# Row maxima enter the attention scores as a broadcast stationary operand instead of through diagonal matrices

**Profiler page.** How to read it: one execution, slowest core, us unless ns; L and a number is a source line. 1 busy time by engine, 2 the same in 40 slices (tenths; PEclk the granted TensorE clock), 3 DMA queues, 4 the chain that set the end, 5 groups by cost and what they waited for, 6 DMA issues and landing times.

```text
span 3176.2 us, 44712 instructions
## 1 busy us (share of the span) xinstructions
PE 3003.0 (95%) x15376; PEld 1566.1 (49%) x15376; DVE 1969.1 (62%) x3474; ACT 993.8 (31%) x1782; POOL 772.0 (24%) x1193
## 2 busy tenths in 40 slices
PE   3799999999999769999999999999999999999999
PEld 3456666566566534444444444444444444444444
DVE  7666776776666556656555656655655665665565
ACT  3465656656555511111111111111111111111112
POOL 3254544444444211201111111110210210120110
PEclk8899999999999979999999999999999999999999
DMA  3333323232323220010010010010010010000002
GB/s 132 100 95 85 105 82 107 80 106 74 107 85 96 87 100 0 0 41 0 0 41 1 0 40 1 0 40 2 0 40 1 0 40 1 0 6 35 0 0 93
DMA packets 93150, 144.68 MB, mean 46 GB/s; under 512 B 6352, under 2 KB 54480, under 8 KB 92880
## 3 DMA queue, kind: packets, MB, share of 16 engines
q1 hardware_dynamic: 93008, 142.64, 14.6%
HBM read 100.67 MB, written 41.94 MB: 45 GB/s over the span
## 4 chain that ended last, share of the span: by engine, by line
PE 63%; issue 0%; DVE 0%; DVEq 0%; ACT 0%; ACTq 0%
PE bank L76 21%; PE bank L77 21%; PE bank L78 21%; DVE x_all L1307 0%; PE bank L1183 0%; DVEq L1090 0%; ACT yT L1210 0%; DVE acc L1233 0%; DVEq L1302 0%; DVEq L1307 0%; ACT silu_t L1195 0%; ACTq L1200 0%; DVEq L1304 0%; ACT L1193 0%; ACTq L1210 0%
## 5 line engine op out<-in xcount | busy, mean ns | idle before, releaser
L1220 DVE SCALAR_TENSOR_TENSOR mid<-bank,mid_scale,silu_t 128x512 f32<-128x512 f32 x512 | 384.1, 750 | 781.2 <-PE bank L78 781.2
L1191 ACT ACTIVATE silu_t<-bank,g_unscale 128x512 f32<-128x512 f32 x512 | 352.6, 689 | 1644.9 <-PE bank L78 1644.9
L743 DVE TENSOR_REDUCE row_max<-bank 128x1 f32<-128x128 f32 (+3 forms) x512 | 227.7, 485 | 300.9 <-PE bank L628 298.8
L76 PE MATMUL bank<-hT_hi,w_even 128*128 (+1 forms) x1024 | 390.2, 381 | 14.9 <-ACT silu_t L1195 8.3
L1225 DVE TENSOR_TENSOR mid_lo<-mid,mid_hi 128x512 f16<-128x512 f32 x512 | 384.1, 750 | 17.6
L77 PE MATMUL bank<-hT_lo,w_even 128*128 (+1 forms) x1024 | 390.2, 381 | 0.0
L78 PE MATMUL bank<-hT_hi,w_even 128*128 (+1 forms) x1024 | 390.1, 381 | 0.0
L76 PE MATMUL bank<-hT_hi,w_odd 128*128 (+1 forms) x1024 | 388.1, 379 | 0.0
L77 PE MATMUL bank<-hT_lo,w_odd 128*128 (+1 forms) x1024 | 388.1, 379 | 0.0
L78 PE MATMUL bank<-hT_hi,w_odd 128*128 (+1 forms) x1024 | 388.1, 379 | 0.0
L657 PE MATMUL bank<-p,v 128*128 128x512 f32 (+3 forms) x1024 | 310.8, 447 | 12.9 <-POOL p L1016 12.9
(11 more groups left out here) (175 smaller groups left out, 4726.6 us busy)
## 6 DMA issues: line engine op xcount, KB each, us to landing
rows<-qk_split SPq DMA_DIRECT2D x64, 512.0 KB, 3.0
w_even<-rows SPq DMA_DIRECT2D x128, 256.0 KB, 4.4
w_even<-rows SPq DMA_DIRECT2D x128, 128.0 KB, 2.6
w_f<-wg SPq DMA_DIRECT2D x10, 1024.0 KB, 5.0
w_f<-wu SPq DMA_DIRECT2D x10, 1024.0 KB, 7.1
w_f<-wd SPq DMA_DIRECT2D x10, 1024.0 KB, 9.6
x_all<-x SPq DMA_DIRECT2D x8, 512.0 KB, 9.0
x_t<-x SPq DMA_DIRECT2D x8, 512.0 KB, 5.9
```

The source lines that it names most:

```text
L76: nc.tensor.matmul(out, s[0], m[0], start=first, stop=False)
L743: nc.vector.tensor_reduce(row_max[:, h % 2, qt:qt + 1], bank[qt % 2][:, 0:(qt + 1) * P], AX.X, ALU.max).then_inc(max_done, 1)
L1191: nc.scalar.activation(silu_t[:, j % RING], g_bank[j % 2][:], ACT.Silu, scale=g_unscale[:, p:p + 1]).then_inc(silu_done, 1)
L1220: nc.vector.scalar_tensor_tensor(mid32[:, j % 2], u_bank[j % 2][:], mid_scale[:, p:p + 1], silu_t[:, j % RING], ALU.mult, ALU.mult).then_i ...
```

**Timings so far.**

| | before |
|---|---|
| time, median of 3 runs | 3183.36 us (3176.86 to 3187.63) |
| the profiled execution | 3177.96 us, span 3176.2 us |
| mean granted TensorE clock, share of full speed | 0.979 |
| TensorE busy / instructions | 3003.0 us (95%) / 15376 |
| VectorE busy / instructions | 1969.1 us (62%) / 3474 |
| ScalarE busy / instructions | 993.8 us (31%) / 1782 |
| GpSimd busy / instructions | 772.0 us (24%) / 1193 |
| TensorE busy, 240 to 370 us of the span | 124.67 of 130 us |
| VectorE busy, 240 to 370 us of the span | 90.83 of 130 us |

**Computes.**

```python
# x: (8, 512, 256); 16 heads of 64; 8 experts of width 1024
h = _layernorm(x) * (1 + ca) + sa
# attention of h
qkv = jnp.einsum('bsh,hf->bsf', x, wqkv).reshape(b, s, 3, H, D)
q, k, v = (qkv[:, :, 0], qkv[:, :, 1], qkv[:, :, 2])
q = rope_alternate(q, pos); k = rope_alternate(k, pos)
q = q / jnp.sqrt(jnp.float32(D))
logits = jnp.einsum('bqhd,bkhd->bhqk', q, k)
causal = jnp.where(jnp.tril(jnp.ones((s, s), dtype=bool))[None, None], 0.0, NEG_INF)
probs = jax.nn.softmax(logits + causal, axis=-1)
ctx = jnp.einsum('bhqk,bkhd->bqhd', probs, v).reshape(b, s, H * D)
attn = jnp.einsum('bsf,fh->bsh', ctx, wo)
x = x + ga * attn
h = _layernorm(x) * (1 + cb) + sb
# experts: acc += (silu(h @ wg) * (h @ wu)) @ wd
x = x + gb * acc
```

**Modification.** The diagonals and ScalarE's part go. VectorE instead turns the four maxima of a head into float16 (`cap`, on 128x4). The maximum column of a query tile is then read as a stationary operand with its one element repeated 128 times, against the constant moving matrix `neg_unit`, a diagonal of -MAX_UNIT. A moving operand of one diagonal covers one query tile, so the transposed scores of a head take ten such matmuls of 128 columns (4 + 3 + 2 + 1) where there were four of 512, 384, 256 and 128.

```diff
@@ -197,10 +197,9 @@
         cos_t = sb(attn, "cos_t", [P, S])
         sin_t = sb(attn, "sin_t", [P, S])
         max_mask = sb(attn, "max_mask", [P, P], F16)
-        neg_ident = sb(attn, "neg_ident", [P, P])
+        neg_unit = sb(attn, "neg_unit", [P, P], F16)
         ident_unit = sb(attn, "ident_unit", [P, P], F16)
         ident16 = sb(attn, "ident16", [P, P], F16)
-        ones15 = sb(attn, "ones15", [P, P], F16)
 
 
 
...
@@ -264,9 +263,9 @@
                     link(nc.gpsimd.memset(ident16[:], 0.0))
                     link(nc.gpsimd.affine_select(out=ident16[:], in_=ident16[:], pattern=[[-1, P]],
                                                  compare_op=ALU.not_equal, fill=1.0, base=0, channel_multiplier=1))
-                    link(nc.gpsimd.memset(neg_ident[:], 0.0))
-                    link(nc.gpsimd.affine_select(out=neg_ident[:], in_=neg_ident[:], pattern=[[-1, P]],
-                                                 compare_op=ALU.not_equal, fill=-1.0 / MAX_UNIT, base=0, channel_multiplier=1))
+                    link(nc.gpsimd.memset(neg_unit[:], 0.0))
+                    link(nc.gpsimd.affine_select(out=neg_unit[:], in_=neg_unit[:], pattern=[[-1, P]],
+                                                 compare_op=ALU.not_equal, fill=-MAX_UNIT, base=0, channel_multiplier=1))
                     link(nc.gpsimd.memset(ident_unit[:], 0.0))
                     link(nc.gpsimd.affine_select(out=ident_unit[:], in_=ident_unit[:], pattern=[[-1, P]],
                                                  compare_op=ALU.not_equal, fill=MAX_UNIT, base=0, channel_multiplier=1))
...
@@ -275,7 +274,6 @@
                     link(nc.gpsimd.affine_select(out=max_mask[:], in_=max_mask[:],
                                                  pattern=[[-1, P]], compare_op=ALU.is_ge, fill=MASKED,
                                                  base=0, channel_multiplier=1))
-                    link(nc.gpsimd.memset(ones15[:], MAX_UNIT))
                     link(nc.gpsimd.memset(neg_half[:], -0.5))
 
                     pool.wait_ge(var_done, 1)
...
@@ -464,7 +462,7 @@
             spare = sb(st, "spare", [P, 2, 2], F16)
             spare32 = sb(st, "spare32", [P, 2])
             row_max = sb(st, "row_max", [P, 2, TT])
-            neg_max = sb(st, "neg_max", [P, 2, S], F16)
+            row_cap = sb(st, "row_cap", [P, 2, TT], F16)
             p32 = sb(st, "p32", [P, 2, PW])
             recip = sb(st, "recip", [P, S])
             ctx32 = sb(st, "ctx32", [P, S])
...
@@ -638,10 +636,12 @@
                         if kt < 3:
                             ready(pe, exp_done, 3 * (hh - 1) + kt + 1)
                         if kt == 0:
-                            pe.wait_ge(diag_done, hh + 1)
+                            pe.wait_ge(cap_done, hh + 1)
                         nc.tensor.matmul(to, k_stack[:, par, i, rows], q_stack[:, par, i, 0, kt * P:], start=True, stop=False)
                         nc.tensor.matmul(to, k_stack[:, par, i, rows], q_stack[:, par, i, 1, kt * P:], start=False, stop=False)
-                        last = nc.tensor.matmul(to, ones15[:], neg_max[:, h % 2, kt * P:], start=False, stop=True)
+                        for qt in range(kt, TT):
+                            cap = row_cap[:, h % 2, qt:qt + 1].to_broadcast([P, P])
+                            last = nc.tensor.matmul(to[:, (qt - kt) * P:(qt - kt + 1) * P], cap, neg_unit[:], start=False, stop=qt == TT - 1)
                         if kt != 2:
                             last.then_inc(st_full, 1)
 
...
@@ -743,6 +743,13 @@
                             nc.vector.tensor_reduce(row_max[:, h % 2, qt:qt + 1], bank[qt % 2][:, 0:(qt + 1) * P], AX.X,
                                                     ALU.max).then_inc(max_done, 1)
 
+                    def cap(b, h):
+
+                        hh = H * b + h
+                        dve.wait_ge(max_done, TT * hh + TT)
+                        nc.vector.tensor_scalar(row_cap[:, h % 2, :], row_max[:, h % 2, :], 1.0 / MAX_UNIT, None,
+                                                ALU.mult).then_inc(cap_done, 1)
+
                     def rotate(b, n, what, t, banks=pair):
 
                         dve.wait_ge(pair_full, t + 1)
...
@@ -875,6 +882,7 @@
                                 rotate(b, g + 2, K, turn(b, h - 1))
                             if more:
                                 maxima(b, h + 1, (2, 3))
+                                cap(b, h + 1)
                             if not first or h >= 1:
                                 finish_context(*before(b, h))
                                 split_context(*before(b, h))
...
@@ -917,6 +925,7 @@
                     rotated_lo(0, 1, Q)
                     rotate_sum(1, K, 4)
                     maxima(0, 0, range(TT))
+                    cap(0, 0)
                     batch(0, True)
                     with dve.Fori(1, B - 1) as b:
                         batch(b, False)
...
@@ -943,15 +952,6 @@
                             nc.scalar.activation(p32[:, h % 2, to:to + w], bank[bk][:, 0:w], ACT.Exp,
                                                  scale=logit_scale[:]).then_inc(exp_done, 1)
 
-                    def diagonals(b, h):
-
-                        hh = H * b + h
-                        act.wait_ge(max_done, TT * hh + TT)
-                        for qt in range(TT):
-                            last = nc.scalar.activation(neg_max[:, h % 2, qt * P:(qt + 1) * P], neg_ident[:], ACT.Copy,
-                                                        scale=row_max[:, h % 2, qt:qt + 1])
-                        last.then_inc(diag_done, 1)
-
                     def reciprocals(b, h):
 
                         hh = H * b + h
...
@@ -973,8 +973,6 @@
                             exponents(b, h)
                             if not first or h >= 1:
                                 reciprocals(*before(b, h))
-                            if not last or h + 1 < H:
-                                diagonals(b, h + 1)
                             if last and g + 2 >= G:
                                 pass
                             elif h % HG == 2:
...
@@ -989,7 +987,6 @@
                     rotated_hi(0, 0, K)
                     rotated_hi(0, 1, Q)
                     rotated_hi(0, 1, K)
-                    diagonals(0, 0)
                     batch(0, True)
                     with act.Fori(1, B - 1) as b:
                         batch(b, False)
```

More of the change, by code:

```diff
@@ L476, in adaln_block_kernel @@
             names = """pair_full pair_free rope_sum rope_hi rope_lo q_stacked k_stacked v_ready
-                s_full max_done diag_done st_full exp_done mask_done pv_full recip_done ctx_done
+                s_full max_done cap_done st_full exp_done mask_done pv_full recip_done ctx_done
                 ctx_part ctx_split x_loaded x1_done x1_stored bn_done2 agg_done var_done2 rstd_done2 xhat_done2
@@ L480, in adaln_block_kernel @@
             (pair_full, pair_free, rope_sum, rope_hi, rope_lo, q_stacked, k_stacked, v_ready,
-             s_full, max_done, diag_done, st_full, exp_done, mask_done, pv_full, recip_done, ctx_done,
+             s_full, max_done, cap_done, st_full, exp_done, mask_done, pv_full, recip_done, ctx_done,
              ctx_part, ctx_split, x_loaded, x1_done, x1_stored, bn_done, agg_done, var_done, rstd_done, xhat_done,
```

**After the run.** New time over old: 1.0025, so close to no change.

The changed kernel takes 3190.07 us (3184.25 to 3196.64) against 3183.35 us (3176.86 to 3187.63), 13 runs each. The ratio is 1.0025, 95% interval 1.0016 to 1.0035: it is slower by 0.25%, where 3165 us was forecast. The profiled execution took 3184.25 us, its span is 3182.5 us and its mean granted TensorE clock 0.980.

The account below looks back on a forecast made before the run. The prediction took TensorE to bound the attention stretch. Its terms, -19 (stalls) + 5 (longer waits) - 5 (clock kept) = -19 us, gave about 3164 us; it predicted 3165 us, between 3146 and 3184.

Parts of the forecast that it names:

- TensorE's wait for the diagonals goes away: At the start of heads' transposed scores, stalls of about 1.06 us shrink to 0 to 0.2 us: 19 us in 21 places.
- What comes back is a longer wait next to the layer norm, 5 us: Where VectorE is busy with the next layer norm, an earlier start lengthens TensorE's wait for hT_lo (8.5 us): 5 us lost.
- Nothing else moves when ScalarE is relieved: In the attention heads, the 512 removed diagonal pieces were taken as ScalarE work otherwise off the path; no size given.
- VectorE's new operation runs in its idle time at 0.17 us: One VectorE operation on four columns per head, 128 times 0.17 us, adds 22 us, mostly in VectorE's idle time.
- Clock kept, 5 us: Behind the diagonal stall, 128-column matmuls last 0.31 us instead of 0.22; without the stall, 5 us of clock is kept.
- Ten matmuls with ten weight loads cost no more than four: In each head's transposed scores, six extra weight loads should hide; one column read 128 times costs no more than a plain load.
- The rival of 3220 us: In transposed scores, loads don't hide, pieces take 0.1 us not 0.055: 58 us more, near 3220; over 0.3% slower had 0.12.
- My sum of 19 us: Net gain forecast for the attention stretch: -19 for the stalls, +5 for longer waits, -5 for clock kept, making -19 us.

**Why the prediction was wrong.**

The main cause of the measured outcome is a collision between VectorE and GpSimd that the freed ScalarE set off. ScalarE, rid of the diagonals, makes the high halves of the rotated queries 0.8 us earlier. GpSimd's subtraction for the low halves (2.14 us) then starts 0.27 us ahead of VectorE's subtraction for `ctx_lo` (the low half of a context product), which takes 2.41 us instead of 0.69, 25 times in all and in every middle batch at the same four heads. With one wait added, so that GpSimd starts behind `ctx_lo`, the changed kernel took 3161.3 us instead of 3190.1. With the removed diagonals put back on ScalarE as idle work, it took 3161.6 us. Neither has a collision, so the collision is worth 29 us, about twice what the change gains without it.

ScalarE has the larger part in this, but not the whole. Counted from the head's first transposed-score matmul, GpSimd moved from 0.56 us behind to 0.24 us ahead, and `ctx_lo` in heads 3, 7 and 11 from 0.19 us ahead to 0.03 us behind, because VectorE makes the cap ahead of it. By these numbers the freed ScalarE alone would put GpSimd in front by 0.05 us, an estimate; no run takes the diagonals away without adding the cap. The cap alone is not enough: with the cap and the diagonals together there was no collision.

Point by point:

- **TensorE's wait for the diagonals goes away.** Right. 22.7 us in 21 places became 2.3 us in 5 places, now for VectorE's cap. The first batch, which has no collision, became 4.0 us shorter.
- **What comes back is a longer wait next to the layer norm, 5 us.** The place was right, the size too small, and most of it was not the wait. With the collision removed (idle diagonals, then GpSimd's wait), head 12 of the six middle batches took 7.9 and 15.1 us more in sum than before. TensorE's wait for `hT_lo`, the low half of the next layer norm's output, grew only from 8.5 us to 11.0 and 13.3 us, and three more traces that keep the old diagonals have 6.6, 10.7 and 11.3 us, so that at most the second value lies above the spread. A lowered clock in head 12 cost 7.6 and 10.6 us instead of 3.5. Head 11, just ahead, became 3.0 and 3.9 us shorter. In the middle batches nearly all of the gain was returned (125.1 and 126.2 us against 125.2). The gain that is left lies in the first and the last batch.
- **Nothing else moves when ScalarE is relieved.** This is the step that failed. I took the 512 diagonal pieces for work whose only effect was the wait of TensorE. In ScalarE's program the diagonals stood ahead of the high halves, on which GpSimd waits. They were the delay that kept GpSimd's subtraction behind `ctx_lo`. Both operations and their order could be read from the timeline before: `ctx_lo` at 505.52 for 0.69 us, GpSimd at 506.26, so a gap of 0.05 us. Without the diagonals (503.96 to 505.24) the high halves could have started 0.8 us earlier; GpSimd would then have been held only by its own work, which ended at 505.54, within 0.02 us of the start of `ctx_lo`, and the new VectorE operation ahead of `ctx_lo` could only make that later. The trace before even shows the cost of such an overlap, in another pair: `hT_lo`, a subtraction of the same size as `ctx_lo`, has a mean of 1411 ns over the 12 from 240 to 1,190 us, and one of 2.41 us runs beside a GpSimd subtraction of 2.38 us that started 0.51 us ahead of it.
- **VectorE's new operation runs in its idle time at 0.17 us.** Roughly right in size: a mean of 0.23 us, 29.2 us in all instead of 22. VectorE's busy time rose by 54 us: the stretched `ctx_lo` added another 42.5 us, and one operation of the layer norm became 11.0 us shorter. VectorE has idle time on average, but not ahead of the rotation in heads 3 and 7, whose output product waits for it: those heads went from 9.85 us to 11.31 and 11.16. And where it is idle time, the operation still makes `ctx_lo` 0.2 us later, as said above.
- **Clock kept, 5 us.** Not in the changed kernel. With head 15 stalled on row maxima, head 0 ran at lowered clock in five of the six middle batches (8.9 us instead of 7.2), where the code of before showed three of six in one trace and six of six in another. With the collision removed head 0 kept its clock (7.24 us in all six, in both runs), but head 12 lost more of it. Over the attention stretch the lowered clock cost 20.7 us before, and 14.1 and 16.3 us without the collision (one minus the granted clock, times the length). That is 4 to 7 us kept, which fits the 5 us; but another trace of the same attention code as before lost 30.3 us, so the fit can be luck.
- **Ten matmuls with ten weight loads cost no more than four.** Right in the trace. Heads without a stall took 7.21 us instead of 7.20, which is 1 to 2 us over 128 heads. A load of one column repeated 128 times took 101 ns, as did the load of the constant matrix. The rival of 3220 us (58 us of extra TensorE work on top of the forecast), which hung on this, did not occur.
- **Not foreseen: 10 us less in the expert stretch.** The kernel before lost 6.6 us in two pauses at the turn of TensorE's expert loop, and half the clock for 3.4 us behind each. The six traces with longer TensorE code ahead of the loop have neither. Eight idle matmuls, placed in a wait and nothing more, brought the kernel before from 3180.9 to 3174.4 us. So the change hid 7 to 10 us of its own damage: in the two traces, which lie 6.3 us apart, the attention stretch grew by 14.8 us (986.9 to 1001.7 us) and the expert stretch shrank by 9.8 us. Each of the two profiled executions lies 5 to 6 us below the median of its kernel.

Measured against the kernel before with the eight idle matmuls (3174.4 us), the change costs about 16 us as it is and gains about 13 us once the collision is gone. The times are of different groups of runs; by the ratios, each to the kernel before of its own group, it is 17 and 13 us. My sum of 19 us was that of the second case, and 6 us too large. Head 12, which gave back more than 5 us, is the likely reason, but the attention stretch of one and the same code differs by 9 us between two traces, so this split is not shown.

The Trainium skill has a rule for the pair, on the page "SBUF — State Buffer", section "SBUF: two separate sides": a VectorE instruction with two SBUF inputs contends with a GpSimd instruction that reads SBUF, and whichever starts first holds the shared port for its whole length. The traces agree in the main: with GpSimd 0.27 us ahead, `ctx_lo` took 2.41 us, which is the 1.87 us that GpSimd still needed and 0.54 us, 0.15 us less than its own 0.69. With `ctx_lo` 0.53 us ahead, in the changed kernel with idle diagonals, it took its 0.69 us, and GpSimd's subtraction, which met the last 0.17 us of it, took about 0.03 us longer, not 0.17.

**What to carry to other kernels.**

Before work is taken off an engine that isn't the bottleneck, read what stands behind that work in the engine's own program and who waits for it: those consumers start earlier, and the question is what they will overlap. Work added ahead of an operation counts too, since it moves that operation towards the others. Where a VectorE and a GpSimd operation that both read two SBUF operands come close to each other, the order decides: here the VectorE subtraction, 0.69 us long, lost 1.72 us when it started 0.27 us second and nothing when it started first, and one wait that fixes the order was worth 29 us, where the rest of the change was worth 13. When a stretch that the diff doesn't touch changes its length, look for waits for issue at loop turns before putting the difference down to the change.

**What the runs showed of the hardware that I had not expected.**

- A little more TensorE code ahead of the expert loop was worth 9.4 to 9.8 us of 3180: 2020.7 us for the expert stretch in the one trace of the kernel before, and 2010.9 to 2011.3 us in six others. The execution times of the run with eight idle matmuls, 6.5 us lower by the medians and 0.28% by the ratio, say the same.
- VectorE's cap on 128x4 took 0.17 us alone, but a mean of 0.32 us in the two runs of the changed kernel without the collision, and 0.91 us beside GpSimd's sums of the rotation, as in the run with GpSimd's wait:

```profile
509.82 1.27 POOL L1021 TENSOR_TENSOR rot<-rot_part 128x512 f32<-128x512 f32 x1
...
510.21 0.91 DVE L750 TENSOR_SCALAR row_cap<-row_max 128x4 f16<-128x4 f32 x1
```

GpSimd's sum runs to 511.09 and the cap to 511.12. So even a tiny operation with one SBUF input took five times as long when it started behind GpSimd's sum, and ended with it.
